# A Fourier mixer: the mirrored even part of the last transform is added by GpSimd instead of VectorE

### Which function is being tuned?

```python
# x (4, 128, 128, 768) f32, w1, w2 (2, 8, 96, 96), b1, b2 (2, 8, 96)
xs = rfft2(x, axes=(1, 2)).reshape(4, 128, 65, 8, 96); xr, xi = real(xs), imag(xs)
o1r = relu(xr @ w1[0] - xi @ w1[1] + b1[0]);  o1i = relu(xi @ w1[0] + xr @ w1[1] + b1[1])
o2r = o1r @ w2[0] - o1i @ w2[1] + b2[0];      o2i = o1i @ w2[0] + o1r @ w2[1] + b2[1]
out = irfft2(softshrink(o2r, 0.01) + 1j * softshrink(o2i, 0.01), s=(128, 128)) + x
```

### What does the change do?

ScalarE copies the whole bank of stage F, scaled, to SBUF, instead of only its odd part; the copies alternate between two buffers instead of three. VectorE adds the straight even part (65 columns) from PSUM as before. GpSimd now adds the mirrored even part (63 columns) from the copy, then the odd part, waits until that has ended, and subtracts the mirrored odd part.

```diff
--- before.py
+++ after.py
@@ -88,13 +88,14 @@
         t2_rest = [sb(f"t2_rest{i}", [P, CK * P], F16) for i in range(2)]
         above = sb("above", [P, CK, 2 * C])
         real_z = sb("real_z", [P, 2, 2 * C])
+        magnitude = sb("magnitude", [P, CL * H])
 
 
         u_hi = [t1_high[0], t1_high[1], t2_high[0]]
         u_lo = [t1_rest[0], t1_rest[1], t2_high[1]]
         UB = len(u_hi)
-        odd_part = [above[:].rearrange("p k c -> p (k c)")[:, i * GC * NSIN:(i + 1) * GC * NSIN]
-                    .rearrange("p (c h) -> p c h", c=GC) for i in range(UB)]
+        f_copies = [above[:].rearrange("p k c -> p (k c)")[:, 0:GC * P], magnitude[:, 0:GC * P]]
+        FB = len(f_copies)
 
         w1_high = sb("w1_high", [C + 1, 2, 2 * C], F16)
         w1_rest = sb("w1_rest", [C + 1, 2, 2 * C], F16)
@@ -115,7 +116,6 @@
         mir = sb("mir", [P, 2, P])
         ones = sb("ones", [P, P])
         sums = sb("sums", [P, LOADS])
-        magnitude = sb("magnitude", [P, CL * H])
         b2_rows = sb("b2_rows", [P, 2 * C])
         b2_half = sb("b2_half", [P, 2 * C], F16)
         b2_scaled = sb("b2_scaled", [P, 2 * C])
@@ -205,9 +205,10 @@
         u_high = sem("u_high")
         u_ready = sem("u_ready")
         f_done = sem("f_done")
-        odd_copied = sem("odd_copied")
+        f_copied = sem("f_copied")
         evened = sem("evened")
         added = sem("added")
+        added_first = sem("added_first")
 
 
         def a_bank(n, g):
@@ -431,8 +432,12 @@
 
             def add_odd(n, g):
                 pool.wait_ge(evened, n * GROUPS + g + 1)
-                r, o = residual(n, g), odd_part[g % UB]
-                nc.gpsimd.tensor_tensor(r[:, :, 1:HALF], r[:, :, 1:HALF], o, ALU.add)
+                r, f = residual(n, g), f_copies[g % FB]
+                e = f[:, 0:GC * NCOS].rearrange("p (c h) -> p c h", c=GC)[:, :, 1:HALF]
+                o = f[:, GC * NCOS:GC * P].rearrange("p (c h) -> p c h", c=GC)
+                nc.gpsimd.tensor_tensor(r[:, :, P - 1:HALF:-1], r[:, :, P - 1:HALF:-1], e, ALU.add)
+                nc.gpsimd.tensor_tensor(r[:, :, 1:HALF], r[:, :, 1:HALF], o, ALU.add).then_inc(added_first, 1)
+                pool.wait_ge(added_first, n * GROUPS + g + 1)
                 nc.gpsimd.tensor_tensor(r[:, :, P - 1:HALF:-1], r[:, :, P - 1:HALF:-1], o,
                                         ALU.subtract).then_inc(added, 1)
 
@@ -744,11 +749,11 @@
                     act.wait_ge(f_done, n * GROUPS + g - UB + 1)
                 nc.scalar.activation(u_hi[g % UB][:], e_bank(g), ACT.Copy, scale=1 / SPLIT).then_inc(u_high, 1)
 
-            def copy_odd(n, g):
+            def copy_f(n, g):
                 act.wait_ge(f_done, n * GROUPS + g + 1)
-                if g >= UB:
-                    act.wait_ge(added, n * GROUPS + g - UB + 1)
-                nc.scalar.activation(odd_part[g % UB], f_odd(g), ACT.Copy, scale=back[n % 2]).then_inc(odd_copied, 1)
+                if g >= FB:
+                    act.wait_ge(added, n * GROUPS + g - FB + 1)
+                nc.scalar.activation(f_copies[g % FB], f_bank(g), ACT.Copy, scale=back[n % 2]).then_inc(f_copied, 1)
 
             for dst in [b2_rows[row:row + 1, :] for row in (0, 32, O_ROW, 96)]:
                 act.dma_start(dst, b2).then_inc(w_in, 16)
@@ -792,17 +797,17 @@
                 for g in range(GROUPS):
                     split_u(n, g)
                     if g >= LAG:
-                        copy_odd(n, g - LAG)
+                        copy_f(n, g - LAG)
                     if more and g + HEAD < GROUPS:
                         split_y(n + 1, g + HEAD)
                     if more and g == GROUPS - 1:
                         split_x(n + 1, 0)
                     if more and g in JOINED:
                         copy_b(n + 1, JOINED.index(g))
-                copy_odd(n, GROUPS - 2)
+                copy_f(n, GROUPS - 2)
                 if more:
                     split_x(n + 1, 1)
-                copy_odd(n, GROUPS - 1)
+                copy_f(n, GROUPS - 1)
 
         @block.vector
         def _(dve):
@@ -987,14 +992,13 @@
                                                ALU.add).then_inc(u_ready, 1)
 
             def add_even(n, g):
-                dve.wait_ge(odd_copied, n * GROUPS + g + 1)
+                dve.wait_ge(f_copied, n * GROUPS + g + 1)
                 if n < IMAGES - 1:
                     i = n * GROUPS + g
                     dve.wait_ge(ring_loaded[i % RING], 16 * (i // RING + 1))
                 r, e = residual(n, g), f_even(g)
-                nc.vector.scalar_tensor_tensor(r[:, :, 0:NCOS], e, back[n % 2], r[:, :, 0:NCOS], ALU.mult, ALU.add)
-                nc.vector.scalar_tensor_tensor(r[:, :, P - 1:HALF:-1], e[:, :, 1:HALF], back[n % 2],
-                                               r[:, :, P - 1:HALF:-1], ALU.mult, ALU.add).then_inc(evened, 1)
+                nc.vector.scalar_tensor_tensor(r[:, :, 0:NCOS], e, back[n % 2], r[:, :, 0:NCOS], ALU.mult,
+                                               ALU.add).then_inc(evened, 1)
 
             prepare_weights()
             for g in range(GROUPS):
```

### What does the profiler show before the change?

How to read it: one execution, slowest core, us unless ns; L and a number is a source line. 1 busy time by engine, 2 the same in 40 slices (tenths; PEclk the granted TensorE clock), 3 DMA queues, 4 the chain that set the end, 5 groups by cost and what they waited for, 6 DMA issues and landing times. The chain is left out here.

```text
span 657.2 us, 16543 instructions; the slowest of 8 cores (633.8 to 657.2 us)
## 1 busy us (share of the span) xinstructions
PE 608.7 (93%) x6480; PEld 514.2 (78%) x6480; DVE 531.1 (81%) x1157; ACT 455.4 (69%) x849; POOL 340.7 (52%) x410
## 2 busy tenths in 40 slices
PE   5788999999999899998999899999899899999795
PEld 4786878778998776776998777777898787776694
DVE  1665676768889878988999878998899968997697
ACT  5444776667666678887776668887776746776584
POOL 3006445450254965662154975663054886664198
PEclk9977888888899999999999999999999999999699
DMA  8931443000166665212176654412075700000045
GB/s 227 258 110 52 119 142 87 9 13 5 52 203 184 206 180 157 87 47 75 32 236 188 216 164 134 132 47 77 1 226 178 255 27 16 14 14 13 16 182 189
DMA packets 45367, 75.08 MB, mean 114 GB/s; under 512 B 7685, under 2 KB 15594, under 8 KB 45290
## 3 DMA queue, kind: packets, MB, share of 16 engines
q1 hardware_dynamic: 45280, 74.03, 37.1%
q10 hardware_dynamic: 10, 0.00, 0.0%
HBM read 44.98 MB, written 25.17 MB: 107 GB/s over the span
## 5 line engine op out<-in xcount | busy, mean ns | idle before, releaser
L427 POOL TENSOR_TENSOR rest<-xs,high 96x512 f16<-96x512 f32 (+2 forms) x136 | 148.5, 1111 | 46.4 <-ACT high L698 41.6
L422 POOL CAST high<-xs 96x1024 f16<-96x1024 f32 x60 | 62.0, 1033 | 116.0 <-PE banks L541 72.4
L435 POOL TENSOR_TENSOR ring<-ring,above 128x252 f32<-128x252 f32 x72 | 48.4, 673 | 126.9 <-DVE ring L996 126.0
L956 DVE SCALAR_TENSOR_TENSOR banks<-banks,scaled,above 128x768 f32<-128x768 f32 (+1 forms) x60 | 60.7, 1012 | 43.5 <-ACT above L723 43.5
L479 PE MATMUL banks<-fx_scaled,xt 128*128 128x128 f32 x576 | 78.6, 284 | 3.6 <-DVE yt L919 3.6
L479 PEld LDWEIGHTS banks<-fx_scaled,xt 128*128 128x128 f32 x576 | 72.0, 198 | 5.9 <-DVE yt L919 5.1
L593 PE MATMUL banks<-gh_high,zt 128*128 128x128 f16 x384 | 72.3, 225 | 2.6 <-DVE zt L979 2.6
L579 PE MATMUL banks<-w_t_high,t_high 128*128 128x192 f16 x260 | 66.2, 255 | 7.6 <-DVE zt L967 6.3
L594 PE MATMUL banks<-gh_rest,zt 128*128 128x128 f16 x384 | 72.3, 225 | 0.0
L595 PE MATMUL banks<-gh_low,zt 128*128 128x128 f16 x384 | 72.2, 224 | 0.0
L509 PE MATMUL banks<-fh_high,yt 128*128 128x128 f16 x384 | 68.9, 223 | 3.4 <-DVE xs L934 2.5
(11 more groups left out here) (162 smaller groups left out, 1887.6 us busy)
## 6 DMA issues: line engine op xcount, KB each, us to landing
xt<-x SPq DMA_DIRECT2D x64, 384.0 KB, 4.2
ring<-x SPq DMA_DIRECT2D x72, 256.0 KB, 3.9
out<-ring SPq DMA_DIRECT2D x72, 256.0 KB, 3.1
out<-xt SPq DMA_DIRECT2D x24, 256.0 KB, 2.0
t_high<-t_high SPq DMA_DIRECT2D x116, 32.0 KB, 1.9
zt<-w SPq DMA_DIRECT2D x1, 192.0 KB
zt<-w SPq DMA_DIRECT2D x1, 144.0 KB
mir<-mirror SPq DMA_DIRECT2D x1, 128.0 KB, 14.5
```

Source lines behind the costliest of these rows:

```text
L422: nc.gpsimd.tensor_copy(high[k % 2][0:C, :, 0:m * P], xs[k % 2][:, :, 0:m, :].rearrange("c r k m -> c r (k m)")).then_inc(x_high, 1)
L427: last = nc.gpsimd.tensor_tensor(rest[k % 2][:, part, 0:m * P], xs[k % 2][:, part, 0:m, :].rearrange("c k m -> c (k m)"), high[k % 2][0:C, ...
L956: nc.vector.scalar_tensor_tensor(d, d, lam[n % 2], above[:, 0:m, :], ALU.add, ALU.min).then_inc(z_ready, 1)
```

### How fast was the old version?

| | before |
|---|---|
| time, median of 3 | 661.25 us |
| profiled execution, time / span | 659.05 / 657.2 us |
| TensorE matmul busy | 608.7 us (93%) |
| VectorE (DVE) busy | 531.1 us (81%) |
| ScalarE (ACT) busy | 455.4 us (69%) |
| GpSimd (POOL) busy | 340.7 us (52%) |
| ScalarE, copy of the odd part (128x252), one | 471 ns |
| ScalarE, copy of a whole bank in split_u (128x512), one | 597 ns |

### What was predicted before the run?

The prediction took GpSimd, at 2.0 us per group, to pace the last image, and TensorE to hide most of its work in images 0 to 2: 661 + 14 + 6 = 681 us, range 674 to 692.

### Did it help?

The edit cost 5.1% of the run time.

The changed kernel takes 694.87 us (median of 4 runs, 692.27 to 695.77) beside 661.29 us of the kernel before: ratio 1.0513, 95% interval 1.0467 to 1.0558. It is slower by 33.6 us, where 681 us (674 to 692) was forecast.

A forecast was written before the change was run, and what follows sets the result against it.

The forecast's parts named there:

- The last image: Image 3, nothing else running: pace goes from VectorE's 1.38 to GpSimd's 2.0 us per group, 24 x 0.6 = 14 us.
- The prediction let the third add wait for the end of the second: GpSimd per group: 0.63 + 0.67 + 0.67 us and a little for the hand-over, about 2.0 us.
- The groups with the next image's transform: Images 0 to 2 while TensorE computes the next transform: its about 2.2 us per group hides GpSimd's 2.0 us.
- The prediction's way to the other side: VectorE paces images 0 to 2: 21 us back against 14 lost, 654 us; chance of faster 0.03.
- The step that failed: Final groups of images 0 to 2, GpSimd at 8.12 of 10 us, splits queued behind adds: 2 us each, 6 us.
- A term left out of the sum: Lower TensorE clock if TensorE idles in the last image: could add some 10 us, not in the 681 us.
- Off the path: ScalarE's copy: ScalarE's larger copy costs 0.60 instead of 0.47 us and stays below GpSimd's about 2.0 us per group.

### Why the direction was right and the time too low

- **Main cause: GpSimd became the engine that sets the pace wherever TensorE's work on the next image does not, and it is slower at this add than VectorE.** VectorE's mirrored even add cost 0.39 us from start to start, GpSimd's costs 0.63 us, and 0.12 us more for the wait that was put behind the add after it. With two adds GpSimd stayed just below VectorE's 1.38 us per group; with three it needs 2.01 us and never waits for another engine. With the mirrored add given back to VectorE, and the larger copy and its two buffers kept, the ratio to the kernel before was 1.009; the whole change had 1.049 on a second chip and 1.051 on the first. The Trainium skill, page "GPSIMD Engine Reference", section "Elementwise — side-by-side cycle accounting", puts an elementwise f32 add on GpSimd at about twice VectorE's time (4497 against 2293 ns for 2048 elements). For these 252 elements the trace shows the same direction with 0.63 against 0.39 us, 1.6 times, though VectorE's instruction here also scales and reads one operand from PSUM.
- **The last image: right, size nearly right.** The forecast was a pace of 2.0 in place of 1.38 us and 14 us on the path. Measured: 2.01 us, and from the first add to the end of the last 48.4 in place of 32.8 us, 15.6 us. The difference is rounding (24 groups at 0.63 us are 15.1 us and not 14) and the last two groups, which came 1.26 us apart before. The prediction let the third add wait for the end of the second. With the wait on the first add instead, a group took 1.89 us.
- **The groups with the next image's transform: almost nothing was lost, as forecast, but VectorE did set the pace of some.** The prediction had TensorE's 2.2 us hide GpSimd's 2.0. That holds for groups 0 to 10 of an image, which come 2.23 us apart in both kernels. VectorE, busy 9.59 of 10 us there, had its load cut to 8.42 and the pace stayed. The prediction's way to the other side was that VectorE sets the pace, so that its shorter work gives 21 us back. That premise held in groups 11 to 16: VectorE was busy 9.80 of 9.80 us there and set the pace of 1.98 us. Nothing came back because GpSimd's three adds need 2.01 us; with the 0.12 us wait gone these groups came 1.90 us apart. With GpSimd adding the mirrored part in groups 0 to 16 alone the ratio was 1.0125 (1.0079 to 1.0170), no different from the 1.0093 with VectorE doing it everywhere.
- **The step that failed: the last groups of images 0 to 2, behind the next image's transform, put at 2 us each, 6 us in all.** Each image's adds took 5.5 us more (56.9 in place of 51.4 us), 16 us in all, and almost none of it was made up behind them: from first adds to first adds the three images took 3.8, 5.8 and 5.5 us more on the cores numbered 0 (granted clock 0.979 before, 0.966 after), 15 us. The 5.5 us are 2.97 us in the five steps from group 16 to 21, 0.76 and 0.73 us in the two groups behind the next image's splits, 0.75 us within one group, whose last add now comes that much later, and 0.2 us in the groups before. The mechanism was named and the size was not worked out. These groups had the 1.38 us pace of the last image, and the prediction's own step from 1.38 to 2.0 us, taken five times, is already 3 us. It was sized from the share of busy time (GpSimd busy 8.12 of 10 us) as if the rest were slack; but that idle time lay almost all in the first part of the stretch, where the groups still came 1.98 us apart and GpSimd waited 0.68 us in each. In the rest of it, and in the two groups behind the splits, the kernel before shows GpSimd's adds and splits nearly back to back. With GpSimd doing the mirrored add in groups 17 to 23 only, the ratio rose from 1.009 to 1.027, some 4 us for each image.
- **A term left out of the sum: TensorE's clock.** A lower clock in the last image was named as a possible 10 us. In the last image it stayed at 1.00 until TensorE had almost nothing left to do (0.67 in the last 8 us of the adds, slowest core), and cost nothing, as GpSimd set the pace. It fell behind the adds of the images before. On the slowest core TensorE was busy 1.70 of 5 us behind image 2's last groups, then ran two stretches of 5 us at a mean granted clock of 0.50, the 1.2 GHz level, and 0.54, where the kernel before had 0.66 in one such stretch and 1.00 behind it. In the second measurement of the whole change two cores of one execution differ by 3.7 us in that image, at mean granted clocks of 0.96 and 0.91. That was the exception: on the other seven cores the time from one image's adds to the next image's, summed over three images, was 287.3 to 289.6 us, no longer than the 289.3 to 291.5 us of the kernel before. The Trainium skill, page "TensorE: Matmul & The Clock Gate", section "What's actually happening", says that the clock is set by how busy the array has recently been; the fall to 0.50 behind 1.70 busy of 5 us agrees.
- **The first measurement's 33.6 us against the 28.7 us between the two cores numbered 0.** The profiled slowest cores are 33.3 us apart. Of the 4.6 us that this has over 28.7 us, 4.0 us lie ahead of image 0's first add, where the change does nothing: that start went from 158.53 to 156.54 us on the cores numbered 0 and from 172.09 to 174.11 us on the slowest. Behind it the two pairs differ by 30.7 and 31.3 us. The second chip gave 30.3 us averaged over the cores and some 32 us for the slowest. So some 31 us is the price of the change, 11 us more than forecast: 9 us from the last groups of images 0 to 2 and 1.6 us from the last image.
- **Off the path: ScalarE's copy.** It was put at 0.60 us after the other whole-bank copy, and takes 0.69. It stays below the pace: with the other copy it makes 1.28 us in a group of 2.01 us, and GpSimd never waits in the last image. With VectorE doing the mirrored add, where GpSimd is not full, the larger copy and the missing third buffer together cost 6 us. The Trainium skill, page "ScalarE: Activation LUTs", section "What ACT_TABLE_LOAD costs", says that each operand that is a pointer adds about 93 ns; this copy scales by a pointer and the other by a constant, and in the trace after the change their means are 687 and 595 ns, 92 ns apart.

### What carries over to other kernels?

Before work is moved to an engine with idle time, its new time per step is compared with the present pace in each stage, and not with its share over the span. GpSimd at 52% was 6% from being the bottleneck in the last image (1.30 of 1.38 us) and had almost no slack in the last groups of every other. Relieving a busy engine gains nothing where another engine paces the stage, and nothing either where the engine that takes the work over is as slow: groups 11 to 16 went from VectorE's 1.98 us to GpSimd's 2.02 us. An operation that makes the next one wait for its own engine costs the hand-over at every step; writing the independent operation in between, with the wait on the one that matters, took 0.12 us off each.

### What did the runs show of the hardware?

- GpSimd's 128x252 f32 adds start 0.63 us apart when none waits for the one just ahead, although each is 0.67 us long; one that waits for the end of the one ahead starts 0.75 us behind it. A negative step in the output cost nothing beside a positive one (0.67 us each).
- With two buffers in place of three and the larger copy, a three-engine chain (ScalarE, VectorE, GpSimd) went from 1.38 us to 1.48 and 1.60 us in turn, while GpSimd's two adds still needed 1.30 us.
- A gap in TensorE's work cost twice on one core: the wait, and then about 2 us in one chunk at a granted clock of 0.50 (5.05 us, against 3.03 us in the kernel before, where the clock was back at 1.00 for most of it).
